# Pad rows by plain stores at the start, mixing blocks by register-addressed loads, all weight folds behind the token stage

### What is the reference?

```python
def layer0(x):                       # x: [128, 32, 512]
    W = cond_weights[itok_B_0_15]    # one of 16 blocks of 32 x 32 for each sequence
    y = einsum('bct,bcd->bdt', x, W) # mixes the 32 tokens of a sequence
    p = softmax(y @ W_gate.T); top_p, top_i = top_k(p, 2)
    h = einsum('bnd,erd->bner', y, A) * route_w
    return x + y @ W_base.T + b_base + einsum('bner,eor->bno', h, B)

def layer1(x):
    q = einsum('bni,bri->bnr', x, B[adapter]); v = einsum('bnr,bor->bno', q, A[adapter])
    s = sigmoid(v @ gate_w.T) + bias; w, idx = top_k(s, 4)   # of 16 experts
    out = sum_e w_e * ((silu(v @ Wg[e].T) * (v @ Wu[e].T)) @ Wd[e].T)
    return x + out + silu(v @ Sg.T) * (v @ Su.T) @ Sd.T      # plus one shared expert
```

### What does the change do?

- The scattered pads are gone. SyncE writes pad rows over all 16 regions of `q_rows` (16 plain stores) beside the token tiles 4 to 7, ahead of every scatter, and GpSimd waits for them before its first scatter. The pad token numbers are made by VectorE at the start.
- The gathers of mixing rows and the product with a mask on GpSimd are gone. SyncE loads the condition numbers into SBUF once, reads four of them per tile into a register, and loads four 32 x 32 blocks onto the diagonal of a zeroed tile `bd`, which now has four buffers.
- `base_w` is issued before the first mixing blocks, and no longer waits for the condition numbers.
- The three folds inside the token tiles move behind them: folds 0 to 3 lie in the last four steps of the pipeline, and 4 to 15 follow.
- ScalarE waits for the three tables ahead of the remaining folds and splits of the down weights, and VectorE's table step waits for all early stores, since the buffers share memory.

The core of the diff:

```diff
 
 
         iota_s = sb1("iota_s", [1, NS])
-        ge = sb1("ge", [1, NS, E1])
+        fills = sb1("fills", [P, NS * E1])
+        ge = fills[0:1, :].rearrange("p (s e) -> p s e", e=E1)
+        zero_tile = fills[:, 0:D]
+        n_pad, n_spare = RPP * ROW, SPARE * ROW
+        pad_rows = fills[:, D:D + n_pad].rearrange("p (j c) -> p j c", c=ROW)
+        spare_rows = fills[:, D + n_pad:D + n_pad + n_spare].rearrange("p (n c) -> p n c", c=ROW)
+        pad_tok = sb1("pad_tok", [P, 2, RPP], I32)
         ts = yT[0:1, :, :, :].rearrange("p s c t -> p (s c t)")[:, 0:4 * NS].rearrange("p (a n) -> p a n", a=4)
         first_use.close()
...
         RB = (R0, R1)
         FB = (H, R0, R1)
 
-        EARLY = {NT - 4: 0, NT - 3: 1, NT - 1: 2, NT: 3, NT + 1: 4, NT + 2: 5, NT + 3: 6}
+        EARLY = {NT: 0, NT + 1: 1, NT + 2: 2, NT + 3: 3}
         rank_ps = HT[:, P:P + 2 * E1]
         s_ps, q_ps = QT[:, 0:E1], QT[:, E1:E1 + R]
...
         @block.sync
         def _(sp):
 
+            def load_mix(u, p):
+                t = U * u + p
+                if late(u, p, U, U):
+                    sp.wait_ge(s["yT_mm"], t - U + 1)
+                for b in range(BPT):
+                    c = sp.value_load(conds[0:1, bass.ds(BPT * t + b, 1)], min_val=0, max_val=N_COND - 1)
+                    sp.dma_start(bd[b * SEQ:(b + 1) * SEQ, p, b, :], cond_w[bass.ds(c * SEQ, SEQ), :])\
+                        .then_inc(bd_in[p], 16)
+
+            def fill_regions(n):
+                for e in range(n * E1 // U, (n + 1) * E1 // U):
+                    sp.dma_start(q_rows[e * REGION:(e + 1) * REGION, :].rearrange("(p j) c -> p j c", j=RPP),
+                                 pad_rows).then_inc(s["pads"], 16)
+
             def step(u, p):
                 t = U * u + p
+                i = t if isinstance(u, int) else None
+                if i == -1:
+                    sp.dma_start(conds[:, :], cond).then_inc(s["cond_in"], 16)
+                    sp.dma_start(xt[:, 0, :], xr[0:P, :]).then_inc(x_in[0], 16)
+                    for n in range(2):
+                        half = slice(n * KC // 2, (n + 1) * KC // 2)
+                        sp.dma_start(stage[1][:, half, :], base_w[:, half, :]).then_inc(base_w_in[n], 16)
+                    sp.wait_ge(s["cond_in"], 16)
+                    sp.wait_ge(s["bd_zero"], 1)
+                v, w = back(u, p, -1, U)
+                if live(v, w, U, NT):
+                    load_mix(v, w)
                 if live(u, p, U, NT):
                     if late(u, p, U, U):
                         sp.wait_ge(s["x1_ready"], t - U + 1)
-                    sp.dma_start(xt[:, p, :], xr[bass.ts(t, P), :]).then_inc(x_in[p], 16)
-                    if isinstance(u, int) and t == 0:
-                        sp.dma_start(gl0_sb[:, :, :], gate_lora0).then_inc(s["gl0_in"], 16)
-                        sp.wait_ge(s["cond_in"], 16 * BPT)
-                        for n in range(2):
-                            half = slice(n * KC // 2, (n + 1) * KC // 2)
-                            sp.dma_start(stage[1][:, half, :], base_w[:, half, :]).then_inc(base_w_in[n], 16)
-                    if isinstance(u, int) and t == 1:
+                    if i != 0:
+                        sp.dma_start(xt[:, p, :], xr[bass.ts(t, P), :]).then_inc(x_in[p], 16)
+                    if i == 1:
                         sp.dma_start(lb0_sb[:, :], lora_b0).then_inc(s["lb0_in"], 16)
                         sp.dma_start(ab_sb[:, :, :], adapter_b).then_inc(s["ab_in"], 16)
                         sp.dma_start(aa_sb[:, :, :], adapter_a).then_inc(s["aa_in"], 16)
                         sp.dma_start(g1_sb[:, :, :], gate1).then_inc(s["aa_in"], 16)
-                        sp.wait_ge(s["made"], 7)
-                        sp.dma_start(acc[TOK:TOK + P, :], zero_tile[:, :]).then_inc(s["zeros_out"], 16)
-                        sp.wait_ge(s["consts"], 5)
-                        for n in range(SPARE):
-                            sp.dma_start(q_rows[E1 * REGION + n * P:E1 * REGION + (n + 1) * P, :],
-                                         pad_row[:, 1 + n % U, :]).then_inc(s["spare_out"], 16)
-                    if isinstance(u, int) and t == U - 1:
+                    if i == U - 1:
 
                         sp.wait_ge(s["split_lo"], 2)
                         sp.wait_ge(s["split_hi"], 2)
                         for b in range(2):
                             sp.dma_start(stage[b], gate_up[b]).then_inc(st_in[b], 16)
+                        sp.wait_ge(s["made"], 6)
+                        sp.wait_ge(s["consts"], 2)
+                        sp.dma_start(acc[TOK:TOK + P, :], zero_tile).then_inc(s["zeros_out"], 16)
+                        sp.dma_start(q_rows[E1 * REGION:ROWS, :].rearrange("(n p) c -> p n c", p=P), spare_rows)\
+                            .then_inc(s["spare_out"], 16)
+                        sp.wait_ge(s["pads_made"], 1)
+                    if i is not None and U <= i < 2 * U:
+                        fill_regions(i - U)
                 v, w = back(u, p, 2, U)
                 if live(v, w, U, NT):
...
             def fill(dst, **how):
                 return pool.iota(dst, allow_small_or_imprecise_dtypes=True, **how)
 
+            pool.memset(bd[:, :, :, :], 0.0).then_inc(s["bd_zero"], 1)
             pool.iota(part_i[:, :], pattern=[[0, 1]], base=0, channel_multiplier=1).then_inc(s["made"], 1)
             pool.memset(ident[:, :], 0.0).then_inc(s["made"], 1)
             pool.memset(ones[:, :], 1.0).then_inc(s["made"], 1)
             pool.memset(head[:, :, :], 0.0).then_inc(s["made"], 1)
-            pool.memset(pad_row[:, :, :], 0.0).then_inc(s["made"], 1)
-            pool.memset(zero_tile[:, :], 0.0).then_inc(s["made"], 1)
             fill(iota_e[:, :], pattern=[[1, E1]], base=0, channel_multiplier=0).then_inc(s["made"], 1)
+            pool.memset(fills[:, 0:D + n_pad + n_spare], 0.0).then_inc(s["made"], 1)
+            pool.iota(pad_tok[:, 0, :], pattern=[[1, RPP]], base=0, channel_multiplier=RPP).then_inc(s["made"], 1)
             pool.wait_ge(s["made"], 7)
 
-            pool.affine_select(out=diag[:, :, :], in_=ones[:, :].rearrange("p (b d) -> p b d", b=BPT),
-                               compare_op=ALU.is_ge, fill=0.0, base=0, pattern=[[-SEQ, BPT], [0, SEQ]],
-                               channel_multiplier=1).then_inc(s["consts"], 1)
-            pool.wait_ge(s["consts"], 1)
-            pool.affine_select(out=diag[:, :, :], in_=diag[:, :, :], compare_op=ALU.is_ge, fill=0.0,
-                               base=SEQ - 1, pattern=[[SEQ, BPT], [0, SEQ]],
-                               channel_multiplier=-1).then_inc(s["consts"], 1)
             pool.affine_select(out=ident[:, :], in_=ident[:, :], compare_op=ALU.not_equal, fill=1.0, base=0,
                                pattern=[[-1, P]], channel_multiplier=1).then_inc(s["consts"], 1)
-            fill(pad_row[:, :, T_COL], pattern=[[P, 1 + U]], base=TOK, channel_multiplier=1)\
-                .then_inc(s["consts"], 1)
+            fill(spare_rows[:, :, T_COL].rearrange("p (a n) -> p a n", n=U), pattern=[[0, SPARE // U], [P, U]],
+                 base=TOK + P, channel_multiplier=1).then_inc(s["consts"], 1)
             fill(head[:, :, T_COL - R], pattern=[[P, NT]], base=0, channel_multiplier=1).then_inc(s["consts"], 1)
-            pool.wait_ge(s["cond_row"], 1)
-
-            def gather_cond(u, p):
-                if late(u, p, U, U):
-                    pool.wait_ge(s["bd_ready"], U * u + p - U + 1)
-                pool.tensor_copy(cidx[:, p:p + 1], cond_row[:, bass.ds(U * u + p, 1)]).then_inc(s["ci_ready"], 1)
-                pool.wait_ge(s["ci_ready"], U * u + p + 1)
+            fill(iota_a[:, :, :], pattern=[[1, NA], [0, R]], base=0, channel_multiplier=0).then_inc(s["consts"], 1)
+            fill(region_f[:, :], pattern=[[REGION, E1]], base=0, channel_multiplier=0).then_inc(s["consts"], 1)
+            fill(iota_s[:, :], pattern=[[1, NS]], base=0, channel_multiplier=0).then_inc(s["consts"], 1)
+
+            pool.affine_select(out=tri[:, :], in_=ones[:, :], compare_op=ALU.is_gt, fill=0.0, base=0,
+                               pattern=[[1, P]], channel_multiplier=-1).then_inc(s["consts"], 1)
+            for n in range(U):
+                pool.dma_start(acc[TOK + (n + 1) * P:TOK + (n + 2) * P, :], zero_tile).then_inc(added[n], 16)
+            pool.wait_ge(s["pads"], 16 * E1)
+
+            def scatter(u, p):
+
+                t = U * u + p
+                pool.wait_ge(s["w_ready"], t + 1)
+                pool.wait_ge(s["rank_step"], 4 * (t + 1))
                 pool.sem_inc(s["pool_held"])
-                pool.indirect_dma_start(
-                    out=wrow[:, p, :], out_offset=None, in_=cond_w,
-                    in_offset=bass.IndirectOffsetOnAxis(ap=cidx[:, p:p + 1], axis=0)).then_inc(w_in[p], 16)
-
-            def step(u, p):
-
-                v, w = back(u, p, -1, U)
-                if live(v, w, U, NT):
```

(146 more changed lines are left out.)

### What does the profiler show before the change?

One profiled execution on the slowest core, in us unless ns is written; L12 is line 12 of the kernel. 1 busy time (PEld: TensorE's weight loads), 2 busy tenths in 40 slices (PEclk: granted clock), 3 DMA queues, 4 the chain that ended last, 5 costly groups with the idle time before them and its releaser, 6 DMA issues.

```text
span 779.3 us, 20747 instructions
## 1 busy us (share of the span) xinstructions
PE 732.8 (94%) x4320; PEld 618.3 (79%) x4321; DVE 486.9 (62%) x1896; ACT 349.8 (45%) x999; POOL 448.9 (58%) x412
## 2 busy tenths in 40 slices
PE   2999999999999998599799999989999999999998
PEld 2889999888887543288678888868888888888886
DVE  2668777777755487356356665646666666655666
ACT  2233323323232217356266666646666666653332
POOL 4437777777765478645375766656666666660000
PEclk9999999999999999799899999999999999999999
DMA  6734334334344796147497987968897988888876
GB/s 181 252 109 131 110 112 131 124 96 131 92 155 142 236 309 220 45 62 97 58 125 98 127 114 97 123 86 109 105 121 100 125 108 112 117 117 215 230 236 217
DMA packets 86729, 106.67 MB, mean 137 GB/s; under 512 B 41120, under 2 KB 44064, under 8 KB 84512
## 3 DMA queue, kind: packets, MB, share of 16 engines
q0 software_dynamic: 26688, 40.82, 38.6%
q1 hardware_dynamic: 57888, 55.58, 24.5%
q10 hardware_dynamic: 2112, 9.81, 3.7%
HBM read 48.36 MB, written 57.80 MB: 136 GB/s over the span
## 4 chain that ended last, share of the span: by engine, by line
PE 63%; POOL 15%; issue 12%; DMA 7%; DVE 1%; POOLq 1%; ACT 1%; SPq 0%; DVEq 0%; ACTq 0%
PE bank L662 60%; POOL q_rows L435 10%; DMA acc<-y_sb,tok_i 5%; POOL q_rows L443 3%; PE bank L833 2%; POOL bd L426 1%; DMA wrow<-in_cond_w,cidx 1%; DMA row_t<-t_rows 1%; POOL wrow L399 1%; PE bank L732 1%; POOL cidx L396 1%; DMA cond_i<-in_cond 0%; SPq L334 0%; DVEq L1187 0%; ACT sg L599 0%
## 5 line engine op out<-in xcount | busy, mean ns | idle before, releaser
L471 POOL DMA_INDIRECT acc<-y_sb,tok_i x144 | 231.2, 1606 | 146.9 <-DMA acc<-y_sb,tok_i 75.7
L662 PEld LDWEIGHTS bank<-qxT,m_tile 128*128 128x128 f32 x1152 | 151.1, 194 | 31.7 <-issue 18.3
L662 PE MATMUL bank<-qxT,m_tile 128*128 128x128 f32 x1152 | 156.1, 279 | 12.1 <-issue 10.7
L435 POOL DMA_INDIRECT q_rows<-rows,slot_i x128 | 128.8, 1007 | 56.8 <-issue 47.6
L662 PE MATMUL bank<-wd_hi,z_hi 128*128 (+1 forms) x352 | 154.5, 439 | 0.2 <-DVE z_lo L912 0.2
L634 ACT ACTIVATE y_sb<-bank,row_t 128x512 f32<-128x512 f32 x144 | 99.0, 687 | 123.0 <-PE bank L662 81.3
L662 PE MATMUL bank<-wd_lo,z_hi 128*128 (+1 forms) x352 | 140.3, 399 | 0.0
L662 PE MATMUL bank<-wd_hi,z_lo 128*128 (+1 forms) x352 | 140.1, 398 | 0.0
L1151 DVE TENSOR_TENSOR z<-sg,bank 128x256 f32<-128x256 f32 x176 | 74.1, 421 | 72.9 <-ACT sg L599 71.7
L599 ACT ACTIVATE sg<-bank 128x256 f32<-128x256 f32 x176 | 67.5, 383 | 72.6 <-PE bank L662 68.5
L1193 DVE CAST tok_i<-row_t 128x1 uint32<-128x1 f32 x144 | 22.1, 154 | 105.0 <-ACT y_sb L634 105.0
(11 more groups left out here) (144 smaller groups left out, 1243.2 us busy)
## 6 DMA issues: line engine op xcount, KB each, us to landing
stage<-in_gate_up ACTq DMA_DIRECT2D x9, 1024.0 KB
wd_raw<-in_down SPq DMA_DIRECT2D x34, 256.0 KB
xt<-in_x SPq DMA_DIRECT2D x32, 256.0 KB, 2.5
stage<-in_gate_up SPq DMA_DIRECT2D x8, 1024.0 KB
acc<-x SPq DMA_DIRECT2D x32, 256.0 KB, 3.2
m_all<-acc SPq DMA_DIRECT2D x32, 256.0 KB, 4.0
out<-m_all SPq DMA_DIRECT2D x32, 256.0 KB, 3.5
row_t<-q_rows SPq DMA_DIRECT2D x144, 10.0 KB
```

The costliest lines, as they stand in the source:

```text
L435: pool.indirect_dma_start(out=q_rows, out_offset=bass.IndirectOffsetOnAxis(ap=slot_i[:, w, k:k + 1], axis=0), in_=rows[:, w, k, :], in_off ...
L471: pool.indirect_dma_start(out=acc, out_offset=bass.IndirectOffsetOnAxis(ap=tok_i[:, p % U:p % U + 1], axis=0), in_=y_sb[:, p % U, :], in_o ...
L662: return pe.matmul(o, lhsT, rhs, start=start, stop=stop)
```

### How fast was the old version?

| What | Value |
|---|---|
| time, median of 3 runs | 783.8 us |
| span of the profiled execution | 779.3 us |
| PE busy | 732.8 us (94%) |
| POOL busy | 448.9 us (58%) |
| DVE busy | 486.9 us (62%) |
| ACT busy | 349.8 us (45%) |
| PE busy in the window 60 to 100 us | 40.00 of 40 us |
| PE busy in the window 310 to 320 us | 6.08 of 10 us |

### Did it help?

Run time went up by 0.59%.

The changed kernel took 787.77 us, the median of 19 runs (784.09 to 793.70), beside 784.35 us for the kernel before (19 runs, 780.15 to 787.38). The ratio is 1.0059, with a 95% interval of 1.0042 to 1.0077: slower by about 4.6 us. The profiled execution has a span of 786.1 us, against 779.3 us before.

What follows compares the result with a forecast made beforehand. TensorE's work was to bound the token stage, then ScalarE's copies and splits the stretch to the first expert product: 12.6 us gained, plus 2 us for a shorter pause, less 1 us for pad stores, 13.6 us; some 770 us, range 760 to 778.

Steps and rivals of the forecast that it cites:

- the term for x loads: Token stage: pad stores (5.4 MB in four steps) share the queue of the x loads, taking 1 us off the gain.
- the premise that in the token stage TensorE works without a gap: Token stage: only TensorE's own work sets its length, so three weight folds less end it about 7.5 us earlier.
- The way to the slow side: Token stage: register loads and transfers delay SyncE; 32 tiles grow 0.5 us each, about 788 us; slower by over 1%: 0.04.
- The start: First mixing block: plain loads of index and block behind base_w replace a 6.35 us gather, saving about 3 us.
- The folds: Three folds leave the token stage; at four products of 621 ns, 2.5 us each, it ends about 7.5 us earlier.
- The pads' path: Behind the token stage: 16 pad scatters leave; first expert product near 313 us instead of 325.6, start and folds included.
- ScalarE's block of copies and splits: Behind the token stage: new bound, about 23 us, from about 287 us instead of near 293 us, done at 310 us.
- TensorE has idle time there for them: Behind the token stage: TensorE has idle time for the three folds moved there.

### Why was the prediction wrong?

The kernel was forecast at 770 us (760 to 778 us) and took 787.8 us, 0.6% more than the kernel before. The main cause: SyncE reads four condition numbers into registers for each tile, and with the issue of the blocks that makes 4.4 us of its time a tile, in front of the x loads. TensorE waited 19 us for x ahead of 100 us; the token stage ended 10.2 us later, although three folds had left it. With the register reads left out (the same four blocks for every tile), and the same 112 MB in 93,000 packets, the kernel took 760.7 us instead of 787.8 us (0.9688 of the kernel before instead of 1.0059), and the token stage ended 27.7 us earlier. The gains from the folds and from the pads are there, near the sizes foreseen; this eats them.

**The step that failed** is the term for x loads, and with it the premise that in the token stage TensorE works without a gap, so that only its own work sets the length: the prediction took off 1 us, for pad stores that share the queue of the x loads, and left SyncE's register reads to the unlikely other side. Compared with a token stage that starts as before and has three folds less (265.1 less about 10.5 is 254.6 us), the measured 275.3 us is some 20 us late, not 1 us. It was SyncE's time, not the bytes: with the gathers by GpSimd put back and the same pad stores, TensorE was busy for 40.00 of 40 us from 20 to 60 us while DMA moved 303 GB/s, and the kernel took 775.6 us. Three things stack up. Twelve blocks ahead of x of tile 1 delayed it to 17.4 us. The bulk loads, and the 7.8 us stand of the load behind them, slid 10.3 us later (30.1 us against 19.8 us in the unchanged kernel), where nothing hid that stand; with the gathers put back such a stand of 6.9 us lay at 21.4 us and cost TensorE nothing. And in tiles 4 to 7 the pad stores raised SyncE's round to 8.7 us and more, above TensorE's 7.2 us. With x issued ahead of the blocks the kernel took 778.2 us, with the pad stores issued by GpSimd 780.7 us; each cures one part. The premise was not quite true of the kernel before either: from 151.8 to 219.4 us its tiles took 7.5 us and not 7.18 us, at GpSimd's pace of 7.52 us. That cost it 3 us, which the change could win back and the prediction did not count; without gathers and register reads the tiles stay at 7.18 us.

**The way to the slow side** that the prediction named, SyncE delayed by register loads and x late, with 788 us, is the one that happened. Its mechanism is right and its shape is not, so that the time fits is luck: not every one of 32 tiles grew by 0.5 us. From 100 us on SyncE's 4.4 us fit under 7.2 us and TensorE had hardly a gap (49.87 us busy from 100 to 150 us); 20.9 us of loss lie in the first eight tiles, where the pipeline is being filled and bulk loads and pad stores share SyncE.

**The start**, foreseen to save 3 us: the first mixing product came at 12.21 us instead of 13.28 us, 1.1 us. TensorE waited for the mixing blocks until then; the fourth was issued only at 7.33 us, after four register reads and behind 1 MB of `base_w`. With the register reads left out the first residual sum starts at 26.7 us, against 30.2 us before and 32.1 us after.

**The folds**, three of them foreseen to take 7.5 us out of the token stage: right in sign, too small. One fold was taken as four products of 621 ns, but the group counted 104 instructions for 13 folds, eight each; in the kernel after, 136 instructions in 17 folds are busy for 59.7 us, 3.5 us a fold, so three are 10.5 us. With the three folds put back into the token stage it was 11.4 us longer and the kernel took 793.95 us: the move is worth about 7.5 us of the whole.

**The pads' path**, foreseen to shrink by 4.1 us between token and expert stage (12.6 us and 2 us less the 10.5 us that came from ahead of it): measured 3.3 us, from 60.5 to 57.2 us. The size was nearly right and the reason only half so. ScalarE's block of copies and splits was to be the new bound, and with three folds put back it was: it waited for the last scatters until 318.80 us and then had no gap to 338.4 us. Two readings of that block were off and nearly cancel: in the kernel before it started at 296.2 us, not near 293 us, and took 20.5 us, not 23 us. In the changed kernel TensorE's folds set the end, 27.72 us without a break, behind waits of 5.54 and 7.12 us for weights. "TensorE has idle time there for them" was wrong, by the same mis-sized fold: 15 folds behind the stage, of 3.5 us each, leave none.

The Trainium skill, in "DMA: Bandwidth & Descriptors", section "Latency and other measured facts", gives a floor of about 600 ns for a `tensor_load`. The reads here are shorter, 268 ns in the median of 128 and 1030 ns at most, so the measurement decides; yet with the register sums, the check and the issue one block takes 1.1 us, and such a read is to be priced.

### What carries over to other kernels?

Price the queue of the engine that issues transfers as you would price TensorE: sum its register reads and issues for one tile, set it against the tile's cadence, and do it for the filling of the pipeline too, where bulk loads and one-time stores share the same queue. A total below the cadence in steady state says nothing about the first tiles. And count instructions, not calls, when a row's mean is turned into the cost of one step: 104 instructions for 13 folds are eight each.

### What was unexpected in the hardware's behaviour?

- A transfer issued behind 2 MB of bulk loads and two smaller stores held SyncE for 7.79 us; with eight GpSimd stores of pad rows issued beside it (four at 33.8 us, four at 40.2 us) it was 13.00 us, and in the kernel before, where only the 2 MB stood right ahead of it (16 small stores had been issued by 17.9 us), 0.78 us. In the four other kernels with the two stores behind the 2 MB it was 6.85 to 8.34 us, whether or not registers were read. So the issuing engine was stopped, and not only its transfers delayed; what limit it hit was not tried.
- The four blocks of a tile cost SyncE 4.4 us with register reads and addresses and 1.82 us without, with as good as equal DMA packets (93215 and 93212).
- The granted clock fell to 0.50, 1.2 GHz, while TensorE waited for x from 39.6 to 47.4 us, and was back at 1.00 from 52 us on. The products after that wait took about 1.5 us longer than the same ones a tile later, so that a small part of the delay was paid twice.
